# Reordering the setup of a two-layer graph network: first node chunks ahead of the edge list, some copies on ScalarE

## The edit

The load of node chunk 0 is issued first on SP, that of chunk 1 behind the edge list and ahead of the weights. On DVE and ACT steps -3 and -2 (statistics and norm of chunks 0 and 1) stand ahead of the work on the edge list. `comb_lo` and the constants come earlier on DVE, the reciprocal of the counts later. ACT makes the copies of `part_sum`, `w1_attr`, `w1_hi` and `acc_seed`. POOL norms its half of chunk 0 before it waits for the constants. The lists are turned on PE, and copied out on DVE, behind step -1. One transposed column goes to another PSUM bank.

```diff
 # SP
+            sp.dma_start(nx[:, 0], node_rows(x, 0, 0)).then_inc(sem("n_in0"), 16)
             sp.wait_ge(sem("pad_written"), 1)
...
                          src[FULL_ROWS * RW:E].rearrange("(a w) -> a w", a=1)).then_inc(e, 16)
+            sp.dma_start(nx[:, 1], node_rows(x, 1, 0)).then_inc(sem("n_in1"), 16)
...
-                if node(c):
+                if node(c) and c >= 2:
 # POOL
-            pool.wait_ge(sem("const_ready"), 2)
...
-                    pool.tensor_tensor(nxc[:, c % 2], nx[:, c % 4], lone_const[:], ALU.add).then_inc(sem("n_xc"), 1)
+                    if c > 0:
+                        pool.tensor_tensor(nxc[:, c % 2], nx[:, c % 4], lone_const[:], ALU.add).then_inc(sem("n_xc"), 1)
...
+                    if c == 0:
+                        pool.wait_ge(sem("const_ready"), 2)
+                        pool.tensor_tensor(nxc[:, c % 2], nx[:, c % 4], lone_const[:], ALU.add).then_inc(sem("n_xc"), 1)
 # PE
             pe.wait_ge(sem("b_post_ready"), 1)
+            pe.wait_ge(sem("part_sum_ready"), 1)
...
-            pe.wait_ge(sem("count_ready"), 1)
...
-            for n in range(5):                       # the turning of the lists
...
-            run_passes(pe, node_step, edge_step)
+            node_step(-1, 0)
+            for n in range(5):                       # the turning of the lists
...
+            run_passes(pe, node_step, edge_step, first_step=0)
 # ACT
-            act.wait_ge(sem("comb_ready"), 1)
...
-            run_passes(act, node_step, edge_step)
+            act.wait_ge(sem("eps_ready"), 1)
+            node_step(-3, 0)
+            node_step(-2, 0)
+            act.wait_ge(sem("comb_ready"), 1)
...
+            act.wait_ge(sem("part_sum_psum"), 1)
+            act.activation(part_sum[:].rearrange("p s f -> p (s f)"), bank[5][:, P:(1 + SCALERS) * P],
+                           ACT.Copy).then_inc(sem("part_sum_ready"), 1)
...
+            act.wait_ge(sem("weights_in"), 16 * 7)
+            act.activation(w1_attr[:], w1_sb[:, 1, :], ACT.Copy)
+            act.activation(w1_hi[:], w1_sb[:, 0, :], ACT.Copy).then_inc(sem("w1_rounded"), 1)
+            act.wait_ge(sem("const_ready"), 2)
+            act.activation(acc_seed[:], bank[6][:, P:(1 + SCALERS) * P], ACT.Copy).then_inc(sem("seed_ready"), 1)
+            run_passes(act, node_step, edge_step, first_step=-1)
 # DVE
             dve.tensor_copy(ws_t[:], bank[0][:, 2 * P:3 * P]).then_inc(sem("weights_copied"), 1)
+            node_step(-3, 0)
+            node_step(-2, 0)
+
             dve.wait_ge(sem("edge_list_in"), 16 * 5)
...
             dve.tensor_copy(b_post_wide[:], b_post_col[:].to_broadcast([P, P])).then_inc(sem("b_post_ready"), 1)
+            dve.wait_ge(sem("comb_copied"), 1)
+            for s, a, block_psum in comb_blocks:
+                last = dve.tensor_tensor(comb_lo[:, a, s, :], block_psum, comb_hi[:, a, s, :], ALU.subtract)
+            last.then_inc(sem("comb_lo_out"), 1)
...
             last.then_inc(sem("const_ready"), 1)
-            node_step(-3, 0)
-            node_step(-2, 0)
...
+            after(dve.reciprocal(inv_count[R], count[R]))
...
+            node_step(-1, 0)
             dve.wait_ge(sem("turned"), 1)
...
-            run_passes(dve, node_step, edge_step, first_step=-1)
+            run_passes(dve, node_step, edge_step, first_step=0)
```

More of the change, by code:

```diff
@@ L496, in _ @@
             pe.wait_ge(sem("b_post_ready"), 1)
+            pe.wait_ge(sem("part_sum_ready"), 1)
             pe.matmul(bank[5][:, 0:P], b_post_wide[:], w_lin_t[:], start=True, stop=True).then_inc(sem("const_psum"), 1)
             pe.wait_ge(sem("row_carry_ready"), 1)
-            pe.transpose(bank[6][0:ROWS, 0:1], row_carry[0:1, 0:ROWS], ident[0:1, 0:1]).then_inc(sem("carry_psum"), 1)
-            pe.wait_ge(sem("part_sum_ready"), 1)
+            pe.transpose(bank[4][0:ROWS, 0:1], row_carry[0:1, 0:ROWS], ident[0:1, 0:1]).then_inc(sem("carry_psum"), 1)
             pe.wait_ge(sem("comb_copied"), 1)
             pe.wait_ge(sem("lone_std_ready"), 1)
-            pe.wait_ge(sem("count_ready"), 1)
             pe.matmul(bank[6][:, P:(1 + SCALERS) * P], b_pre_wide[:], part_sum[:].rearrange("p s f -> p (s f)"),
@@ L510, in _ @@
             mm.then_inc(sem("const_psum"), 1)
-            for n in range(5):
[L513 to L517, removed]
             pe.wait_ge(sem("comb_lo_out"), 1)
@@ L716, in edge_step @@
                     outputs(k - 1, i)
-            run_passes(pe, node_step, edge_step)
+            node_step(-1, 0)
+            for n in range(5):
+                pe.wait_ge(sem("to_turn_ready"), n + 1)
+                for h, to in ((0, bank[4]), (1, bank[7])):
+                    mm = pe.transpose(to[:, n * ROWS:(n + 1) * ROWS], to_turn[0:ROWS, n, h * P:(h + 1) * P],
+                                      ident[0:ROWS, 0:ROWS])
+            mm.then_inc(sem("turned"), 1)
+            run_passes(pe, node_step, edge_step, first_step=0)
         @block.scalar
@@ L943, in edge_step @@
                         seed(k + 1, 0, i)
-            run_passes(act, node_step, edge_step)
+            act.wait_ge(sem("eps_ready"), 1)
+            node_step(-3, 0)
+            node_step(-2, 0)
+            act.wait_ge(sem("comb_ready"), 1)
+            act.activation(comb_x[:], bank[1][:, 0:P], ACT.Copy)
+            for s, a, block_psum in comb_blocks:
+                last = act.activation(comb_hi[:, a, s, :], block_psum, ACT.Copy)
+                if a == SD:
+                    last = act.activation(comb_sd[:, s, :], block_psum, ACT.Copy)
+            last.then_inc(sem("comb_copied"), 1)
+            act.wait_ge(sem("part_sum_psum"), 1)
+            act.activation(part_sum[:].rearrange("p s f -> p (s f)"), bank[5][:, P:(1 + SCALERS) * P],
+                           ACT.Copy).then_inc(sem("part_sum_ready"), 1)
+            act.wait_ge(sem("count_ready"), 1)
+            act.activation(to_turn[0:ROWS, 3, :], count[0:ROWS, :], ACT.Ln, bias=1.0).then_inc(sem("amp_ready"), 1)
+            act.wait_ge(sem("weights_in"), 16 * 7)
[4 more added lines that the diff above has]
+            run_passes(act, node_step, edge_step, first_step=-1)
         @block.vector
@@ L969, in _ @@
             dve.tensor_copy(ws_t[:], bank[0][:, 2 * P:3 * P]).then_inc(sem("weights_copied"), 1)
[L970 to L989, removed]
             def node_step(k, i):
@@ L1076, in node_step @@
                     last.then_inc(sem("n_mv2"), 1)
-            dve.wait_ge(sem("part_sum_psum"), 1)
-            dve.tensor_copy(part_sum[:].rearrange("p s f -> p (s f)"),
-                            bank[5][:, P:(1 + SCALERS) * P]).then_inc(sem("part_sum_ready"), 1)
+            node_step(-3, 0)
+            node_step(-2, 0)
+            dve.wait_ge(sem("edge_list_in"), 16 * 5)
+            dve.wait_ge(sem("pos_ready"), 1)
+            dve.tensor_copy(pos1[R], pos_i[R])
+            dve.tensor_scalar(to_turn[R, 0, :], src_i[R], 2.0, None, ALU.mult).then_inc(sem("to_turn_ready"), 1)
+            after(dve.tensor_copy(dst_f[R], dst_i[R]))
+            dve.tensor_scalar(to_turn[R, 1, :], dst_f[R, 1:RW + 1], float(N - 1), None, ALU.min).then_inc(sem("to_turn_ready"), 1)
+            dve.tensor_tensor(first[R], dst_f[R, 1:RW + 1], dst_f[R, 0:RW], ALU.not_equal)
+            after(dve.tensor_tensor(final[R], dst_f[R, 1:RW + 1], dst_f[R, 2:RW + 2], ALU.not_equal))
+            dve.tensor_scalar(keep_sb[R], first[R], -1.0, 1.0, ALU.mult, ALU.add)
+            dve.tensor_scalar(reset_sb[R], first[R], RESET, None, ALU.mult)
+            dve.tensor_scalar(lift_sb[R], first[R], -RESET, None, ALU.mult)
+            after(dve.tensor_tensor(start_mark[R], first[R], pos1[R], ALU.mult))
+            dve.tensor_tensor_scan(start_scan[R], start_mark[R], start_mark[R], 0.0, ALU.max, ALU.max).then_inc(sem("start_scanned"), 1)
+            after(dve.tensor_scalar(far_sb[R], pos1[R], float(FAR), None, ALU.add))
+            after(dve.tensor_tensor(far_diff[R], dst_f[R, 1:RW + 1], far_sb[R], ALU.subtract))
+            after(dve.tensor_tensor(far_pick[R], far_diff[R], final[R], ALU.mult))
+            dve.tensor_tensor(to_turn[R, 2, :], far_pick[R], far_sb[R], ALU.add).then_inc(sem("to_turn_ready"), 1)
+            dve.memset(row_carry[:], 0.0)
             dve.wait_ge(sem("row_max_psum"), 1)
@@ L1088, in _ @@
             dve.tensor_copy(b_post_wide[:], b_post_col[:].to_broadcast([P, P])).then_inc(sem("b_post_ready"), 1)
+            dve.wait_ge(sem("comb_copied"), 1)
+            for s, a, block_psum in comb_blocks:
+                last = dve.tensor_tensor(comb_lo[:, a, s, :], block_psum, comb_hi[:, a, s, :], ALU.subtract)
+            last.then_inc(sem("comb_lo_out"), 1)
             dve.wait_ge(sem("carry_psum"), 1)
-            after(dve.tensor_copy(carry_col[R], bank[6][0:ROWS, 0:1]))
+            after(dve.tensor_copy(carry_col[R], bank[4][0:ROWS, 0:1]))
             after(dve.tensor_scalar(seg_start[R], start_scan[R], carry_col[R], None, ALU.max))
```

(12 more changed lines are left out.)

## The computation

```python
edge_index = jnp.stack([src, dst])
h = jnp.maximum(_layernorm(x), 0.0)
x = x + pna(h, edge_index, ...)        # max, min, mean, std of messages per receiver,
                                       # three degree scalers, W_post, W_lin
h = jnp.maximum(_layernorm(x), 0.0)
x = x + mean_and_mlp(h, edge_index, edge_attr, ...)   # mean of edge_attr per receiver, two-layer MLP
```

```python
log_deg = jnp.log(deg_c + 1.0)
scaled = jnp.concatenate([agg, agg * log_deg, agg / log_deg], axis=-1)
out = (jnp.concatenate([x, scaled], axis=-1) @ W_post.T + b_post) @ W_lin.T + b_lin
```

## The kernel as it stood

| what | us |
|---|---|
| time, median of 3 | 1425.65 (1424.48 to 1427.43) |
| the profiled execution: its time | 1425.24 |
| the profiled execution: its span | 1423.4 |
| PE busy in the span | 1360.6 (96%) |
| DVE busy in the span | 1294.2 (91%) |
| ACT busy in the span | 1165.3 (82%) |
| setup: wait of DVE for the edge list (weights copied before it) | 6.25 |
| setup: statistics of chunks 0 and 1 on DVE, from 23.88 to 29.25 | 5.4 |
| setup: copies of `acc_seed` on DVE, from 29.25 to 29.88 | 0.6 |
| setup: copies of `w1_attr`, `w1_hi` on DVE, from 32.45 to 33.06 | 0.6 |
| setup: copy of `part_sum` on DVE | 0.48 |
| setup: `comb_lo` on DVE, 12 tiles | 2.46 |
| setup: reciprocal of the counts on DVE | 1.75 |
| load of `W_post` by ACT's queue, 832 KB, issue to landing | 5.5 |

### Its profile

One profiled execution on the slowest core, in us unless ns is written; L12 is line 12 of the kernel. 1 busy time (PEld: TensorE's weight loads), 2 busy tenths in 40 slices (PEclk: granted clock), 3 DMA queues, 4 the chain that ended last, 5 costly groups with the idle time before them and its releaser, 6 DMA issues.

```text
span 1423.4 us, 34524 instructions
## 1 busy us (share of the span) xinstructions
PE 1360.6 (96%) x8403; PEld 1186.2 (83%) x8403; DVE 1294.2 (91%) x4180; ACT 1165.3 (82%) x2813; POOL 1029.6 (72%) x1281
## 2 busy tenths in 40 slices
PE   4899999999999997899999999999999999999994
PEld 3799999999999985788888888888888888888883
DVE  6999999999999994899999999999999999999981
ACT  2799999999999984688888888888888888888872
POOL 1777777777777776577787777777777777777722
PEclk8799999999999998999999999999999999999997
DMA  3455555555555584434444434444544444444300
GB/s 102 164 200 206 206 201 204 206 206 203 201 203 197 207 280 134 107 114 120 131 135 127 123 122 126 123 126 129 146 131 127 128 127 126 126 127 135 119 17 12
DMA packets 128443, 210.96 MB, mean 148 GB/s; under 512 B 19711, under 2 KB 66042, under 8 KB 128395
## 3 DMA queue, kind: packets, MB, share of 16 engines
q1 hardware_dynamic: 105450, 161.83, 35.7%
q0 software_dynamic: 21952, 47.55, 10.8%
q10 hardware_dynamic: 992, 1.05, 0.3%
HBM read 123.96 MB, written 90.27 MB: 150 GB/s over the span
## 4 chain that ended last, share of the span: by engine, by line
PE 88%; issue 5%; DVE 3%; POOL 2%; DMA 1%; ACT 1%; SPq 0%; POOLq 0%; DVEq 0%; ACTq 0%
PE bank L547 13%; PE bank L587 9%; PE bank L588 9%; PE bank L591 9%; PE bank L556 6%; PE bank L686 5%; PE bank L674 5%; PE bank L572 3%; PE bank L573 3%; PE bank L574 3%; PE bank L530 3%; PE bank L538 3%; PE bank L647 3%; PE bank L649 3%; PE bank L612 1%
## 5 line engine op out<-in xcount | busy, mean ns | idle before, releaser
L587 PE MATMUL bank<-comb_lo,agg_hi 128*128 128x384 f32 x784 | 276.8, 353 | 0.8 <-ACT bank L878 0.8
L588 PE MATMUL bank<-comb_hi,agg_hi 128*128 128x384 f32 x784 | 264.0, 337 | 0.0
L591 PE MATMUL bank<-comb_hi,agg_lo 128*128 128x384 f32 x784 | 263.9, 337 | 0.0
L417 POOL DMA_INDIRECT rows<-table,index x196 | 205.7, 1050 | 60.8 <-issue 60.8
L455 POOL DMA_INDIRECT y<-nout,index x196 | 200.8, 1024 | 50.8 <-issue 50.0
L417 POOL DMA_INDIRECT hs<-table,index x196 | 190.8, 973 | 56.5 <-issue 56.5
L384 POOL TENSOR_TENSOR runs<-rows,b_all 128x512 f32<-128x512 f32 x98 | 125.8, 1283 | 112.3 <-DVE rows L1058 112.3
L547 PE MATMUL bank<-w_sb,nut 128*128 128x128 f32 x1568 | 200.8, 281 | 0.8 <-ACT nut L795 0.7
L547 PEld LDWEIGHTS bank<-w_sb,nut 128*128 128x128 f32 x1568 | 182.8, 192 | 19.5 <-issue 10.6
L777 ACT ACTIVATE nh<-rows,nms,nrs 128x128 f32<-128x128 f32 x392 | 161.7, 483 | 1.3 <-DVE nms L1031 0.7
L400 POOL TENSOR_SCALAR rows<-nx,nmv,nrs 128x128 f32<-128x128 f32 x196 | 153.9, 794 | 0.0
(11 more groups left out here) (177 smaller groups left out, 3611.8 us busy)
## 6 DMA issues: line engine op xcount, KB each, us to landing
table<-rows SPq DMA_DIRECT2D x98, 512.0 KB, 3.4
nx<-in_x SPq DMA_DIRECT2D x98, 256.0 KB, 2.8
y<-nout SPq DMA_DIRECT2D x98, 256.0 KB, 2.0
inv<-inv_row SPq DMA_DIRECT2D x49, 256.0 KB, 4.7
keepm<-keepm_row SPq DMA_DIRECT2D x49, 256.0 KB, 5.4
attr<-in_edge_attr SPq DMA_DIRECT2D x48, 256.0 KB
keep<-keep_row SPq DMA_DIRECT2D x49, 128.0 KB, 3.6
reset<-reset_row SPq DMA_DIRECT2D x49, 128.0 KB, 4.4
```

What stands on the lines that cost most here:

```text
L417: pool.indirect_dma_start(out=to[:, s, j, :], out_offset=None, in_=of, in_offset=bass.IndirectOffsetOnAxis(ap=column(which, c, j), axis=0) ...
L587: pe.matmul(acc[:, 0:SCALERS * P], hi, w_lo, start=False, stop=False, skip_group_check=True)
L588: pe.matmul(acc[:, 0:SCALERS * P], hi, w_hi, start=False, stop=False, skip_group_check=True)
L591: mm = pe.matmul(acc[:, 0:SCALERS * P], lo, w_hi, start=False, stop=(a == SD), skip_group_check=True)
```

## Forecast, written ahead of the run

VectorE was taken to bound the setup, PE the node pass. Step -1 8.3 us earlier, less 2.7 for lists with 0.5 absorbed, gave about 6; less 0.5 for the clock: 1425.65 less 5.5, 1420.1 us, between 1417.5 and 1423.8.

## On the chip

About level: a run takes 0.36% less time than it did.

The changed kernel takes 1420.93 us (median of 6 executions, 1419.79 to 1422.69), beside 1426.21 us for the kernel before in the same comparison: ratio 0.9964, 95% interval 0.9951 to 0.9976, so 5.1 us less by the ratio.

The account below looks back on a forecast made before the run.

Parts of the forecast that it names:

- That the gain goes straight to the end: Node pass: PE is busy all of the time, so the setup's gain reaches the end with nothing to take it up.
- The statistics off the path, 5.4 us: Setup on VectorE: statistics of chunks 0 and 1, 5.4 us, move into the 6.25 us wait for the edge list.
- About 1 us later: Setup: edge list lands, or chunk 1's statistics end, about 1 us later, since 256 KB go ahead of it.
- The copies on ScalarE, 1.7 us: Setup: copies given to ScalarE take another 1.7 us off VectorE's path.
- That step -1 begins at 27.8 us: End of VectorE's setup: step -1 starts near 27.8 us instead of 36.10, 8.3 us earlier.
- the 0.6 us that the sum added for a wait on the constants' products: Setup: VectorE waits some 0.6 us for the constants' products, counted as an added cost.
- The lists, "only put off": Copying out of turned lists, 2.7 us, goes behind step -1: first chunk gains it, second pays most of it again.
- the 2.2 that the sum charged: At chunk 1's x1: the lists' 2.7 us paid again, with perhaps 0.5 of its 1.12 us wait absorbed.
- The predicted 6 us at chunk 1's x1: Start of the node pass: chunk 1's x1, at 42.53 before, comes about 6 us earlier.
- The clock, 0.5 us given back: Early node pass: if PE's clock rises less than 6 us earlier, some gain goes back, taken as 0.5 us.

## Looking back

### Why the prediction was right, and which step of it was off

**The main cause.** The kernel is 5.1 us faster by the ratio 0.9964 because VectorE's chain of setup work ends earlier, and PE, which is busy practically all of the time from 50 us on, gets through its first chunks earlier. Most of this did not come from the loads and statistics moved ahead of the edge list. With these alone added to the kernel before, the ratio was 0.9994 (0.9985 to 1.0003), 0.9 us. With these alone taken out of the changed kernel it was 0.9973 (0.9963 to 0.9984), 3.8 us. The gain is mainly in the rest: 1.7 us of copies given to ScalarE, `comb_lo` laid into a wait of 0.99 us, and about 1 us kept of the lists put behind the first chunk. The copies and the lists were each put back alone; the place of `comb_lo` was not, so its share is read from one trace.

**That the gain goes straight to the end** was right from chunk 4 on. In the eight profiled kernels the time left after the last node chunk's x1 was 886.6 to 887.7 us, while that x1 itself moved between 531.31 and 537.95. Ahead of chunk 4 the lists and the clock took part of it back, as told below.

**The statistics off the path, 5.4 us** was right as a removal: alone they made the stretch from the first edge work to step -1 5.28 us shorter.

**"About 1 us later" for the start of the edge work**, the price put on the 256 KB sent ahead of the list, was the step that failed. It was 4.8 us (16.32 instead of 11.54), which nearly cancels the statistics' 5.4. VectorE stood 5.40 us in front of chunk 1's load. That load was in SP's queue behind the 97 full rows of `src` and their short tail. The tail's issue held SP for 4.50 us, and the 97 rows went through the DMA one at a time: 120 of chunk 1's 128 packets were done at 9.76 us, the last 8 ran behind those rows and ended at 14.02. The rows weigh more than the issue. When the tail's issue took 2.00 us, with the same program on SP and the copies back on VectorE, chunk 1 was issued 2.50 us earlier and ended VectorE's wait only 1.02 us earlier. With chunk 1 issued ahead of the edge list, the edge work began at 13.09 and the kernel took 1418.17 us. With only the 97 rows split into 96 and 1, the tail's issue took 0.25 us, all of chunk 1's packets were done at 10.12, the edge work began at 12.30 and the kernel took 1418.14 us. The prediction asked how many bytes go ahead of the list, and not what stands ahead of chunk 1 in its own queue, although VectorE's order makes everything wait for chunk 1. The trace of the kernel before had a sign of it, where every other issue of the edge list took 0.25 to 0.34 us:

```profile
2.83 2.29 SPq L268 DMA_DIRECT2D keepm<-in_src  x1
```

**The copies on ScalarE, 1.7 us** was right: with them back on VectorE that stretch was 16.00 us instead of 14.29, and the kernel took 1422.10 us.

**That step -1 begins at 27.8 us** was wrong with the failed step: it was 30.61. The delay was 3.8 us above its term. Some of it came back. `comb_lo`, 2.46 us, for which PE had stood waiting 7.99 us, now lies where VectorE had waited 0.99 us for the transposed carries; the sum had no term for that. And the 0.6 us that the sum added for a wait on the constants' products was no addition: that wait is 0.49 us in the changed kernel and was 0.50 before. One more term was missing the other way, about 0.75 us: the product of counts on VectorE took 1.17 us instead of 0.42 beside a GpSimd addition.

**The lists, "only put off", their 2.7 us paid again by the second chunk** was right in kind. The payment came in two parts: chunk 1 followed chunk 0 by 6.10 us and chunk 2 chunk 1 by 6.14, where both had been 4.99. Together that is 2.26 us, near the 2.2 that the sum charged, but only half of it at chunk 1. With the lists ahead of step -1 again the kernel took 1422.45 us, and the intervals were 4.99 and 4.97. The deferral kept about 1 us, more than the nothing that "put off" suggests (0.9 us at chunk 2, 1.3 us at chunk 97). The predicted 6 us at chunk 1's x1 were 4.33.

**The clock, 0.5 us given back** is near what the trace has. In the changed kernel PE's clock was at half (0.50) from 48 to 50 us, and chunk 4's x1 came 6.06 us after chunk 3's; with the loads and statistics put back it was 0.96 in that stretch, and the same step took 5.23 us. The six products of 128x512 there took 2.5 us (from 48.87 to 51.40) against 1.5 (from 48.33 to 49.82). In the kernel before, with its first such products at 52.14 and the clock at 0.95, the step took 5.20 us. So about 0.8 us went there in this execution. The windows, first of the changed kernel and then of the one with loads and statistics put back (stretch, its us, busy of PE, weight load, DVE, ACT, POOL, PE clock, DMA share, GB/s):

```profile
48.00:50.00 2.00, 2.00 (x9) 1.81 (x9) 1.53 (x5) 1.99 (x6) 1.17 (x2) 0.50 0.36 141
```

```profile
48.00:50.00 2.00, 2.00 (x13) 1.64 (x12) 1.54 (x6) 2.00 (x6) 1.13 (x2) 0.96 0.08 29
```

Both have PE busy for all of the 2.00 us; at half clock that is 9 products, at nearly full clock 13.

**The total.** 1420.1 us were forecast and 1420.93 measured, yet the trace of the changed kernel shows only 2.3 us at the last chunk. It adds up: chunk 0's x1 is 5.44 us earlier than before, the lists take back 2.26 in the next two steps, the clock 0.84 by chunk 4, and 2.34 are left. The profiled executions themselves differ by 2.6 us (1425.24 and 1422.69), and this one of the changed kernel was the slowest of six. Single executions of one kernel differ by 3 to 4 us. A part of the spread is seen: in executions with the same program on SP's queue the issue of `src`'s tail took 2.00, 3.97, 4.35 and 4.50 us, and the wait for chunk 1 ended at 13.48, 13.94, 14.29 and 14.50. The rest stays open, as only one execution of each kernel is traced. The terms by the trace add up to less than the medians do, so part of the agreement in the total is luck: 5.5 us were forecast by a sum whose delay was 3.8 us too small.

### What to carry to other kernels

Work moved into a wait is worth what it no longer costs, less what it now waits for itself: follow its own input back through its queue, entry by entry, not only by bytes. Work that is put behind the first step of a pipeline comes back in the next steps, except what those steps had idle. Where the steady state has no slack, give the engine that ends the setup less to do, and read its gain as the length of a stretch inside the setup, from one instruction to another. The stretch from the first edge work to step -1 showed the copies' 1.7 us, where the ratios' intervals overlapped. A single absolute time, such as the last chunk's x1, does not: it carries the spread of its own execution.

### What the runs showed of the hardware

**A row count of 97 held up the queue behind it.** The short entry after the 97-row load took SP 2.00 to 4.50 us in seven kernels; after one of 96 rows and one of 1 row, 0.25. The Trainium skill, "DMA: Bandwidth & Descriptors", section "Why a DMA increments its semaphore by 16 and not by 1", says that a load is spread over the largest number of engines up to 16 that divides its outer sizes, and names 96 partitions for 16 engines and 127 for one. By that rule 97 rows run on one engine and 96 on 16. The trace agrees, though its packets do not name their engine: behind the 97 rows, about 47 ns apart, the last 8 of chunk 1's 128 packets, a sixteenth, ran alone from 13.32 to 14.02 us, 3.6 us after the other 120 were done. With the split all 128 were done at 10.12. Why the issue on SP is held as well, and for so varying a time, stays open.

**A VectorE instruction with two SBUF inputs waited for GpSimd's.** The same instruction, 98 partitions x 256, took 0.42 us before, with GpSimd idle. Timeline of the changed kernel, where it met a GpSimd addition of two SBUF tiles:

```profile
28.40 1.27 POOL L398 TENSOR_TENSOR xdc<-nx,lone_const 128x512 f32<-128x512 f32 x1
...
28.78 1.17 DVE L1117 SCALAR_TENSOR_TENSOR keepm_sb<-runs,inv_count 98x256 f32<-98x256 f32 x1
```

The addition ends at 29.67, VectorE's instruction at 29.95, as if most of it had run only behind it. The Trainium skill, "SBUF — State Buffer", section "Who interferes with whom", says that such a pair shares one read port, and that the later of the two is blocked until the first is done; the trace agrees, with 1.17 us beside 0.42. In all six kernels in which the two met, VectorE's instruction ended 0.28 to 0.29 us after GpSimd's addition; in the two where they did not meet it took 0.42. It was not tried by itself.
